# A graph layer with a routed expert layer: fourteen expert tiles run during the last routing, and split weights pass through scratch

**Profile.** The page is one execution under the profiler, slowest core; times in us unless marked ns, Lnnn a source line. Parts: engine busy times, 40 slices in busy tenths (PEclk is TensorE's granted clock), DMA queues, the critical chain, the costliest instruction groups (busy, mean ns, idle before and its releaser), DMA issues.

```text
span 1790.1 us, 23828 instructions
## 1 busy us (share of the span) xinstructions
PE 1668.9 (93%) x6278; PEld 1059.1 (59%) x6278; DVE 1525.4 (85%) x2512; ACT 598.5 (33%) x549; POOL 1233.3 (69%) x1115
## 2 busy tenths in 40 slices
PE   5899999999999999999999999999997599999960
PEld 5555555555555555555555555555565478888850
DVE  2778898998998998998998998998988678888855
ACT  2322222222222222222222222222222288888850
POOL 0476568678678678678778768768777447787870
PEclk9999999999999999999999999999998599999995
DMA  9999999999999999999999999999976732222218
GB/s 211 298 316 325 324 314 318 325 316 326 327 304 335 318 322 329 330 310 330 328 317 325 328 317 324 332 315 316 337 224 198 181 89 83 81 83 80 83 58 349
DMA packets 346818, 479.90 MB, mean 268 GB/s; under 512 B 34233, under 2 KB 337937, under 8 KB 346001
## 3 DMA queue, kind: packets, MB, share of 16 engines
q1 hardware_dynamic: 204816, 250.33, 47.6%
q10 hardware_dynamic: 130880, 206.22, 35.1%
q0 software_dynamic: 11072, 22.76, 3.8%
HBM read 443.84 MB, written 35.37 MB: 268 GB/s over the span
## 4 chain that ended last, share of the span: by engine, by line
PE 63%; DVE 15%; issue 7%; POOL 7%; DMA 4%; SPq 3%; DVEq 0%; ACT 0%; POOLq 0%; ACTq 0%
PE bank L824 31%; DVE adjT L994 8%; PE bank L928 6%; PE bank L916 6%; PE bank L837 5%; PE bank L832 5%; PE bank L834 5%; POOL y_slots L776 2%; DVE xn L982 2%; POOL adj_rest L705 2%; PE bank L419 2%; SPq L410 2%; DMA y_far<-y_slots 2%; POOL expert_regions L714 2%; PE bank L425 1%
## 5 line engine op out<-in xcount | busy, mean ns | idle before, releaser
L994 DVE STREAM_TRANSPOSE adjT<-nat 128x3328 f32<-128x3328 f32 x238 | 834.3, 3544 | 87.4 <-PE bank L837 87.4
L705 POOL TENSOR_TENSOR adj_rest<-adjT,adj_high 128x512 fp32r<-128x512 f32 (+1 forms) x600 | 733.2, 1254 | 212.1 <-ACT adj_high L599 212.1
L824 PE MATMUL bank<-adjT,h_rows 128*128 128x512 f32 (+1 forms) x1920 | 832.2, 586 | 3.5 <-DVE h_rows L965 3.0
L824 PEld LDWEIGHTS bank<-adjT,h_rows 128*128 128x128 f32 x1920 | 359.5, 190 | 417.2 <-issue 402.6
L599 ACT ACTIVATE adj_high<-adjT 128x2560 fp32r<-128x2560 f32 (+1 forms) x120 | 274.9, 2291 | 799.9 <-PE bank L837 799.7
L776 POOL DMA_INDIRECT y_slots<-spare,place_now x188 | 236.0, 1255 | 100.8 <-issue 60.7
L832 PE MATMUL bank<-adj_high,h_high 128*128 128x512 f32 (+1 forms) x600 | 278.3, 464 | 0.0
L837 PE MATMUL bank<-adj_rest,h_high 128*128 128x512 f32 (+1 forms) x600 | 235.1, 392 | 4.8 <-POOL adj_rest L705 3.4
L834 PE MATMUL bank<-adj_high,h_rest 128*128 128x512 f32 (+1 forms) x600 | 231.4, 386 | 0.0
L714 POOL DMA_INDIRECT expert_regions<-rows,dest x158 | 159.0, 1006 | 41.3 <-issue 40.7
L832 PEld LDWEIGHTS bank<-adj_high,h_high 128*128 128x128 f32 x600 | 112.9, 188 | 46.6 <-issue 27.7
(11 more groups left out here) (151 smaller groups left out, 1470.2 us busy)
## 6 DMA issues: line engine op xcount, KB each, us to landing
nat<-in_adj ACTq DMA_DIRECT2D x468, 416.0 KB, 7.8
nat<-in_adj SPq DMA_DIRECT2D x468, 416.0 KB, 7.6
spare<-expert_regions SPq DMA_DIRECT2D x47, 260.0 KB, 2.9
y_near<-y_slots SPq DMA_DIRECT2D x3, 1792.0 KB, 10.4
xin<-in_x SPq DMA_DIRECT2D x19, 256.0 KB, 9.0
x_kept<-x SPq DMA_DIRECT2D x19, 256.0 KB, 10.0
h_rows<-in_L_gnn_item_feat SPq DMA_DIRECT2D x12, 256.0 KB, 8.7
y_slots<-spare,place_now POOLq DMA_INDIRECT x188
```

The costliest lines, as they stand in the source:

```text
L705: pool.tensor_tensor(adj_rest[:, i % TS, WHOLE + j, 0:k.n], adjT[:, i % TS, WHOLE + j, 0:k.n], adj_high[:, j, 0:k.n].bitcast(F32), ALU.sub ...
L824: pe.matmul(acc[k.s][:, 0:k.n], h_rows[:, i * KP + j, :], adjT[:, i % TS, j, 0:k.n], start=(i == 0 and j == 0), stop=False)
L994: dve.transpose(adjT[:, i % TS, :, a * BLK:b * BLK].rearrange("p k (r a) -> p r k a", a=BLK), nat[:, s, 0:b - a, :].rearrange("p r (k j) - ...
```

**Timings so far.**

| what | value |
|---|---|
| median of 3 runs | 1792.8 us (1791.37 to 1794.31) |
| the profiled execution, its time | 1791.84 us |
| the profiled execution, its span | 1790.1 us |
| TensorE (PE) busy | 1668.9 us, 93% |
| VectorE (DVE) busy | 1525.4 us, 85% |
| ScalarE (ACT) busy | 598.5 us, 33% |
| GpSimd (POOL) busy | 1233.3 us, 69% |
| moved over the span | 479.90 MB, mean 268 GB/s |

**Computes.**

```python
x = x + relu(adj @ (item_feat @ W_item.T + b_item) + layernorm(x) @ W_user.T + b_user)
xt = layernorm(x)
logits = xt @ Wr + br                               # 8 experts
top_p, top_idx = top_k(softmax(logits), 2)
weights = top_p / top_p.sum(axis=-1, keepdims=True)
xn = layernorm(xt)
xe = xn[None] * ln_g[:, None, :] + ln_b[:, None, :]
h = gelu(einsum('end,edh->enh', xe, W1) + b1[:, None, :])
y = einsum('enh,ehd->end', h, W2) + b2[:, None, :]
out = x + (weights[:, :, None] * take(y, top_idx)).sum(axis=1)
```

**Change tried.** Tiles are numbered so that the first 14 are full tiles from the first 16 chunks. A first table names them during chunk 18, and they run ahead of the end of the routing; the routing of chunks 17 to 19 is cut into steps that stand between tiles 0 to 9, and a second table names the other 33 tiles. The weights are no longer held: in chunks 2 to 17 one half of an expert (W1 or W2) is read, split and written to scratch per chunk, and each tile reads its expert's two halves from there. The scale and shift of the last norm, which were folded into W1 and its bias, are applied to the turned rows. The x rows of a chunk are asked for at the end of the chunk before; x1 has one buffer instead of two. The core of the diff:

```diff
+    EARLY = 14
+    KNOWN = LAST - 3
+    split_dram = nc.dram_tensor("split_weights", [E, P, 2, 2 * H + 8], F32, kind="Internal").ap()
...
 @block.sync
-                if k.fixed and k.c == CH:
-                    sp.wait_ge(adj_turned, CH * (2 * PIECES))
-                    sp.dma_start(w1_raw, W1.rearrange("e d h -> d e h")).then_inc(w1_loaded, 16)
...
+                    if i == 3 and k1.there and splitting(k1):
+                        store_parts(k1)
+                    if i == 5 and nxt.there:
+                        bring_x(nxt)
+                    if i == 5 and k.there and splitting(k):
+                        load_part(k)
...
+            def load_w(k, part, w, here):
+                e = sp.value_load(entry(early_e, tab_e, k), min_val=0, max_val=E - 1)
+                sp.dma_start(w[:, k.s, :].bitcast(F32), split_dram[bass.ds(e, 1), :, part, :].rearrange("a p n -> (a p) n")
+                             ).then_inc(here[k.s], 16)
+            def load_tile(k):
+                b = k.back(1)
+                if not k.fixed or k.c < NT:
+                    load_x(k)
+                    free(sp, gelu_ready, (k.c - 1) * HC)
+                    load_w(k, 0, w1s, w1_here)
+                if not k.fixed or b.c >= 0:
+                    free(sp, yT_ready, b.c - 1)
+                    load_w(b, 1, w2s, w2_here)
...
+                if k.fixed and k.c == EARLY - 2:
...
+                    sp.wait_ge(ends_ready, 1)
+                    fill_up(sp, range(E))
+                if k.fixed and k.c == EARLY - 1:
+                    for s in range(2):
+                        sp.wait_ge(scattered[s], scatters(At(CH - 2 + s, s, CH // 2 - 1)))
+                    sp.wait_ge(filled, 16 * (E + 1))
+                    sp.wait_ge(table_ready, 1)
...
+            sp.wait_ge(early_ready, 1)
+            sp.wait_ge(adj_turned, CH * (2 * PIECES))
+            sp.wait_ge(w_stored, 32 * SPLITS)
+            chunks(sp, load_tile, EARLY + 2, 1, NT)
...
 @block.scalar
+                    if i == 0 and k1.there and splitting(k1):
+                        act.wait_ge(w_loaded, 16 * (k1.c - FIRST_SPLIT + 1))
+                        act.activation(w_high[:], w_raw[:], ACT.Copy).then_inc(w_high_ready, 1)
...
+                act.activation(x_hi[:, k.s, :], x_bank[:], ACT.Identity, bias=w1_cols[:, k.s, 1:2],
+                               scale=w1_cols[:, k.s, 0:1]).then_inc(x_hi_ready, 1)
...
 @block.gpsimd
+                    if i == 0 and k1.there and splitting(k1):
+                        pool.wait_ge(w_high_ready, k1.c - FIRST_SPLIT + 1)
+                        pool.tensor_tensor(w_rest[:], w_raw[:], w_high[:].bitcast(F32), ALU.subtract
+                                           ).then_inc(w_rest_ready, 1)
...
+            def late_routing(n):          # after the scatters of tile n
+                if n == 0:
+                    rstd(2, K19)
+                if n in (1, 2):
+                    if n == 1:
+                        dest_there(K18)
+                    dispatch(K18, K18.tiles()[2 * n - 2:2 * n])
+                if n == 3:
+                    second_weight(K19)
+                if 5 <= n < 5 + len(K19.tiles()):
+                    if n == 5:
+                        dest_there(K19)
+                    dispatch(K19, K19.tiles()[n - 5:n - 4])
...
 @block.vector
-            def first_weights(k):
-                dve.tensor_copy(w1s[:, k.s, :, :].rearrange("p x h -> p (x h)"), w1f[:, bass.ds(e * (2 * H), 2 * H)])
-            def second_weights(k):
-                dve.tensor_copy(w2s[:, k.s, :, :].rearrange("p x h -> p (x h)"), w2f[:, bass.ds(e * (2 * H), 2 * H)]
...
+            def rows_full(k):
+                dve.tensor_scalar(x_full[:, k.s, :], x_bank[:], w1_cols[:, k.s, 0:1], w1_cols[:, k.s, 1:2], ALU.mult, ALU.add
+                                  ).then_inc(x_full_ready, 1)
...
+            def late_routing(n):          # at the end of tile n
+                if n == 0:
+                    destinations(K17, ps_w)
+                    route_top(K18)
+                if n == 1:
+                    residual(K19, route_turn)
+                if n == 2:
+                    route_weights(K18)
+                if n == 3:
+                    second_norm(K19)
+                if n == 4:
+                    destinations(K18, route_ranks)
+                if n == 5:
+                    dispatch_rows(K19)
+                if n == 6:
+                    route_top(K19)
+                if n == 7:
+                    route_weights(K19)
+                if n == 8:
+                    destinations(K19, route_ranks)
+                if n == 9:
+                    late_table()
...
             def tile(k):
-                bb, nxt = k.back(2), k.back(-1)
+                old, nxt = k.back(3), k.back(-1)
+                if not k.fixed or old.c >= 0:
+                    results(old)
+                rows_full(nxt)
+                rows_rest(nxt)
```

More of the change, by code:

```diff
@@ L77, in graph_moe_kernel @@
     SKIP = LAST * U - START_LAST
+    EARLY = 14
+    KNOWN = LAST - 3
+    assert KNOWN * K * U - E * (U - 1) >= EARLY * U and EARLY % 2 == 0
     assert tuple(out.shape) == (N, D)
@@ L190, in graph_moe_kernel @@
[L190 to L197, removed]
@@ L276, in graph_moe_kernel @@
         cols_ready = sem("cols_ready")
+        cols_stored = sem("cols_stored")
+        early_ready = sem("early_ready")
+        w_loaded = sem("w_loaded")
+        w_high_ready = sem("w_high_ready")
+        w_rest_ready = sem("w_rest_ready")
+        w_stored = sem("w_stored")
+        w1_here = [sem(f"w1_here{s}") for s in range(2)]
+        w2_here = [sem(f"w2_here{s}") for s in range(2)]
+        x_full_ready = sem("x_full_ready")
         xs_loaded = [sem(f"xs_loaded{s}") for s in range(2)]
@@ L390, in load_adj @@
             for s, n, _, a, b in halves(k, i):
-                after(eng, adj_turned, k.c * (2 * PIECES) + (n - NAT))
+                if i == 0 and not k.fixed:
+                    wait_alone(eng, adj_turned, k.c * (2 * PIECES) + (n - NAT))
+                else:
+                    after(eng, adj_turned, k.c * (2 * PIECES) + (n - NAT))
                 for g in ranges:
@@ L445, in scatters, with entry, splitting @@
             return (k.before * 4 + len(k.tiles())) * (K * 16)
+        def entry(early, late, k):
+            if k.fixed and k.c < EARLY:
+                return early[0:1, k.c:k.c + 1]
+            return late[0:1, k.c - EARLY:k.c - EARLY + 1] if k.fixed else late[0:1, bass.ds(k.c - EARLY, 1)]
+        def splitting(k):
+            return k.there and (not k.fixed or FIRST_SPLIT <= k.c < FIRST_SPLIT + SPLITS)
+        K17, K18, K19 = At(LAST - 2, 1, 8), At(LAST - 1, 0, 9), At(LAST, 1, 9)
+        assert LAST == 19 and FIRST_SPLIT + SPLITS == CH - 2
         def fill_up(eng, experts):
@@ new lines, in store_parts @@
+            def store_parts(k):
+                wait_alone(sp, w_rest_ready, k.c - FIRST_SPLIT + 1)
+                e = k.before - 1
+                for n, part in enumerate((w_high, w_rest)):
+                    at = slice(n * H, (n + 1) * H)
+                    sp.dma_start(split_dram[e, :, k.s, at] if k.fixed else
+                                 split_dram[bass.ds(e, 1), :, k.s, at].rearrange("a p h -> (a p) h"),
+                                 part[:].bitcast(F32)).then_inc(w_stored, 16)
@@ new lines, in bring_x @@
+            def bring_x(k):
+                free(sp, x1_ready, k.c - 1)
+                xr = k.rows(x)
+                move_rows(sp, k, lambda t, t0, m: xin[0:m, k.s, t, :], lambda t, t0, m: xr[t0:t0 + m, :],
+                          (xin[:, k.s, :, :], xr.rearrange("(t p) d -> p t d", p=P) if not k.last else None),
+                          x_loaded[k.s], 16)
+                free(sp, rem_turned, k.c)
+                sp.dma_start(rem_nat[:, 0:k.n // BLK, :],
+                             k.rows(adj)[:, REM0:N].rearrange("(r a) j -> a r j", a=BLK)
+                             ).then_inc(rem_loaded, 16)
@@ L483, in step @@
-                for i in range(PIECES):
+                for i in range(PIECES):
+                    if k.fixed and k.c == 2 and i == 0:
+                        sp.wait_ge(cols_ready, 1)
+                        sp.dma_start(split_dram[:, :, 0, 2 * H:2 * H + 8].rearrange("e p c -> p e c"), cols[:]
+                                     ).then_inc(cols_stored, 16)
+                        sp.dma_start(split_dram[:, :, 1, 2 * H:2 * H + 8].rearrange("e p c -> p e c"), cols[:]
+                                     ).then_inc(cols_stored, 16)
+                    if i == 0 and k2.there:
+                        keep_x1(k2)
+                    if starting and i == 1:
+                        bring_x(k)
@@ L484, in step @@
                     if k.there and not (starting and i == 0):
                         load_adj(sp, k, i, range(NG) if starting and i == 1 else (0, 1))
[L486 to L516, removed]
@@ new lines, in step, with keep_x1 @@
```

(159 more changed lines are left out.)

403 lines of the change are left out of this document (175 added, 228 removed).

**Predicted.** The prediction took TensorE to bound the chunk and tile stages, with a hole between them. From 1792.8 us it took 49 for the hole and added 4, 7 and 5: about 1760 us, between 1742 and 1786.

**Effect.** Run time went up by 1.1%.

The changed kernel took 1813.24 us in the median of four runs (1807.82 to 1818.06), the kernel before 1793.55 us beside it: a ratio of 1.0108 with a 95% interval of 1.0076 to 1.0141, so about 20 us slower. The profiled execution took 1814.02 us. Some kernels with the new weight traffic scatter more from one execution to the next than the kernel before; where a single trace is not like its kernel's median, the text says so.

A forecast was written before the change was run, and what follows sets the result against it.

The forecast's parts named there:

- The hole between the stages: Between last chunk's matmuls and first down projection: about 63 us, 14 us allowed for starting tiles, so about 49 us gained.
- The chunk stage pays 5 us of a possible 38: Chunk stage: 12.6 MB of added weight transfers cost 5 us of a possible 38, since TensorE ends the waits.
- The bytes as the strongest way to the other side: Chunks at their transfer limit show all 38 us, tiles grow 19 us; ends near 1806 us; chance of slower 0.10.
- The late routing in tiles 0 to 13: Tiles 0 to 13 share the late routing: 4 us of small matmuls, 7 us of stalls from GpSimd's added scatters.
- The tile period stays: Expert tiles: 6.4 us per tile for 47 tiles is TensorE's and stays; weight reads of 1.06 MB per tile fit.
- The tail stays: After the last tile: the time to the kernel's end does not change.

**Why the prediction was wrong.**

It forecast 1760 us and a faster kernel; the kernel got slower, to 1813 us. The gain came about as forecast. Two costs were put far too low: the chunk stage lost 25.3 us instead of 5, and the expert tiles 43.8 us instead of 11. The main cause of the outcome, of those that a run isolates, is the place of one GpSimd instruction in the chunk loop: the split of the weights, 1.27 us a chunk, was put ahead of the five adj rests of the chunk's first piece, behind a copy by ScalarE. With that one instruction moved behind the adj rests, and every byte still moved, the kernel took 1783.58 us, 0.9929 of the kernel before instead of 1.0108; chunks 3 to 17 fell from 68.0 to 66.43 us each. The tiles' loss is the larger miss by 33 us against 20, and most of it has no shown cause. It did not make the kernel slower by itself, as that run shows; nor, by subtraction, did the chunk stage: without those 33 us the kernel would have taken about 1780 us.

- **The hole between the stages gives back 49 us: right.** From the last chunk's last matmul to the first down projection it was 62.8 us and became 16.1, 46.7 less; 14 us had been allowed for the start of the tiles.
- **The chunk stage pays 5 us of a possible 38, for bytes: wrong, and this is the step that failed and turned the sign.** The prediction asked only whether 12.6 MB more would fit beside the adj loads, took it that TensorE ended the waits there, and never laid the two new instructions into the engines' order. The stage lost 25.3 us in the profiled execution: 18.2 us in chunks 3 to 17 by the order on GpSimd, 5.1 us in the last two chunks, 7.5 us in chunk 2, less 5.5 us at the start. With the split moved, chunks 3 to 17 took 23.8 us less, so they were 5.6 us shorter than before the change; what gave these 5.6 us was not separated. The 7.5 us returned in none of the other six traces. In chunk 18 the chain of waits of the changed kernel runs through the first table's some twenty small VectorE instructions, from 1314.90 to 1321.56 us; no run took them out. GpSimd was 69% busy over the span, and such a share says nothing of one piece of a chunk: in the kernel before, the fifth adj rest of a first piece was done at 1138.63 us and TensorE's matmul that reads it began at 1138.68. The Trainium skill says on its page "PSUM — Partial Sum Buffer", section Engine vs sequencer instructions, that the queues of ScalarE, VectorE and GpSimd are strict FIFO. The trace agrees: the adj rests started at 1151.53 us, when the weight rest ahead of them was done, after GpSimd had waited 4.85 us for the weight's copy. The kernel before had instructions of the same size: a rest of 128x512 numbers took GpSimd 1.25 us and a pass over 128x512 numbers took ScalarE 0.6 to 0.7, so a price of about 1.9 us per chunk could have been estimated from the diff; 1.59 were measured.
- **The bytes as the strongest way to the other side, near 1806 us: wrong as the cause.** Its own terms, 38 us in the chunks, 19 us in the tiles and 11 us for the late routing, add up to about 1812 us, so that the measured 1813 lies beside it by luck. With the split moved, TensorE was busy 200.00 of 200 us while 337 GB/s moved. Some executions do fall behind: in one of a kernel with the split moved, the bias and scale columns stored with the weights, and 22 early tiles, VectorE's turning of adj waited 31.5 us for the loads of adj. Why it did is not shown; in the other kernels' traces the loads kept up through these chunks.
- **The late routing in tiles 0 to 13 costs 11 us, 4 of small matmuls and 7 of stalls: wrong too, right in kind and far too small.** First to last down projection grew by 43.8 us. The matmuls of the routing are only about 2 us of it. TensorE's idle time grew by 29.1 us, and its busy time by 14.7 with a granted clock of 0.95 instead of 1.00. Issuing the padding of all region ends in front of tile 14's rows left TensorE idle for 13.4 us; with 22 early tiles and the padding spread over eight tiles, the stretch was 7.2 us shorter and the kernel 10.6 us faster. The store of the last chunk's x1, in SyncE's queue ahead of tile 3's rows, cost 5.3 us, and went when it was asked for later. With those and the last rows' scatters spread, 31.8 us over the kernel before remained, about 4 of them one late scatter in that trace. The stalls were laid to GpSimd; how the rest divides between VectorE's routing steps and GpSimd's scatters stays open: 21 us of added VectorE work cost 7.9 us there.
- **The tile period stays, with the weights read on the way: right.** In the tiles behind the routing it is 6.47 us against 6.42, with TensorE busy 100.00 of 100 us at 245 GB/s.
- **The tail stays: right**, 57.2 us against 57.4.

**What to carry to other kernels.**

When work is moved into a loop that another engine bounds, write down the helper engine's order and the time by which the bounding engine needs each product; a helper that is 69% busy on average can be full in the one piece where the new instruction lands. Put added work behind what the bounding engine waits for, not ahead of it: the same instruction cost 1.59 us a chunk in one place and left TensorE without an idle moment in the other. A queue that issues loads in order should neither wait for a late product nor issue a row of long stores in front of the next tile's rows. And work moved out of a hole is not free where it lands: the hole gave back 46.7 us here, and the tiles that took over its routing lost 43.8.

**What was not expected of the hardware.**

With the weight split moved, the chunk stage ran at 337 GB/s and 66.43 us per chunk, shorter than the 66.8 us of the kernel before at 320 to 325 GB/s: the rate before was not a limit. Near it, though, executions scatter: eight runs of the kernel with the split moved, the columns stored with the weights and 22 early tiles took from 1774.8 to 1805.6 us, and the profiled one, of 1796.4 us, waited for adj in chunks 8 to 17. GpSimd's scatters kept their pace, 1.3 us busy each, when VectorE's weight copies were gone. That does not clear the copies of slowing them: a new VectorE instruction of 0.81 us a tile, the scale and shift, stands where two copies of 0.75 and 0.68 us stood.
